# Neighbour sums by row gathers instead of a count matrix, and two tokens per expert-weight product, in a fused graph and mixture kernel

### What is the reference?

```python
xn = layernorm(x)
h = layernorm(xn) * gamma + beta
summed = segment_sum(h[src], dst)                # 21250 edges, 1250 nodes
mean = summed / maximum(count(dst), 1)
gnn = relu(mean @ W_l.T + b_l + h @ W_r.T) + xn
q, k, v = relu(xn @ Wq.T), relu(xn @ Wk.T), xn @ Wv.T    # 16 heads of 32
mix = (q . (v k) / (q . sum(k) + 1e-15)) @ proj.T + proj_b
x1 = x + gnn + mix
y = layernorm(x1)
# product keys: 8 heads, top 16 of 256 + 256 scores, top 16 of the sums
fs, fi = topk(...)                               # fi = i0 + i1, below 512
out = x1 + sum over heads and ranks of gelu(y . down[fi]) * softmax(fs) * up[fi]
```

### What was edited?

Stage 1 stores each tile of P to a tensor `products` in device memory, through two buffers. In stage 2 there is no count matrix. Chunks have 128 edges, in groups of six. For each chunk POOL copies one column of source indices to a slot and issues an indirect DMA that gathers 128 rows of 512 float32 (256 KB) from `products` into one of six row slots; DVE makes the one-hot of the destinations (float32, 128 x 128, three chunks in one operation); PE multiplies it with the rows in two float32 products of 256 and 257 columns, the last column being ones, which gives the degree. DVE divides by the degree and adds R directly from PSUM. The transposes of counts, the copies of ACT and the products with P are gone, and the centring of the query weights lies between tiles. In stage 3 one product serves two tokens: the stationary operand has the 64 low-bit one-hots of tokens t and t+63, the moving one has 16 columns, and the high and low parts of the weights are two products that accumulate; of the result the blocks that pair a token with itself are used. DVE multiplies them with the gelu directly from PSUM, without ACT's copy.

```diff
-    NC = edge_cols.shape[1] // 2
+    E = 128
+    NC = dst_cols.shape[1]
     CH = NC // 2
-    AB = 418
-    AW = 3 * AB
+    AW = 1254
...
-    GC = 4
+    GC = 6
+    GC_SHIFT = 10
+    GC_INVERSE = -(-2 ** GC_SHIFT // GC)
     GROUPS_MAX = -(-NC // GC)
-    RING = 2
+    HC = GC // 2
...
     LO, HI = 64, 8
-    TP = 126
...
+        products = nc.dram_tensor("products", [N, D], F32)
...
+        rows = arena[:, 0:GC * (D + 1)].rearrange("p (u c) -> p u c", u=GC)
+        P = arena[0:T, 15240:16264].rearrange("p (u c) -> p u c", u=2)
+        icol = arena[:, 18824:18824 + NC + GROUPS_MAX * GC].bitcast(U32)
+        D1 = arena[:, 17288:17288 + GC * E].rearrange("p (u n) -> p u n", u=GC)
...
+        Lh_flat = arena[:, 13056:17152].bitcast(F16)
+        Lh = Lh_flat.rearrange("p (a q t) -> p a q t", a=2, t=64)
+        iotaL = arena[:, 17152:19200].bitcast(F16).rearrange("p (q t) -> p q t", t=64)
+        Hh = arena[:, 19200:20736].bitcast(F16).rearrange("p (s q a t) -> p s q a t", s=3, q=HI, a=2)
...
+        W_out = ps[:, 5:7, :].rearrange("p b (q a j g) -> p (b q) a j g", a=2, j=4, g=2)
...
+            with sp.Fori(0, NT // 2) as i2:
+                for u in range(2):
+                    sp.wait_ge(p_out, i2 * 2 + (u + 1))
+                    sp.dma_start(products[ds((i2 * 2 + u) * T, T), :], P[:, u, :]).then_inc(p_stored[u], 16)
...
+            pool.wait_ge(pads_ready, 1)
+            for u in range(2):
+                pool.wait_ge(p_stored[u], 16 * (NT // 2) + 1)
+            pool.wait_ge(bounds_ready, 1)
+
+            def gather(m):
+                first = pool.value_load(bounds[0:1, 0, ds(m, 1)], min_val=0, max_val=NC)
+                groups = pool.value_load(bounds[0:1, 1, ds(m, 1)], min_val=0, max_val=GROUPS_MAX)
+                before = pool.value_load(bounds[0:1, 2, ds(m, 1)], min_val=0, max_val=GROUPS_MAX * NT)
+                with pool.Fori(0, groups) as n:
+                    k = before + n
+                    for u in range(GC):
+                        pool.wait_ge(slots_free, k * GC + (u + 2))
+                        nc.gpsimd.tensor_copy(islot[:, u:u + 1], icol[:, ds(first + n * GC + u, 1)])\
+                            .then_inc(index_step, 1)
+                        pool.wait_ge(index_step, k * GC + (u + 1))
+                        pool.sem_inc(sums_open, 1)
+                        nc.gpsimd.indirect_dma_start(
+                            rows[:, u, 0:D], None, products[:, :],
+                            bass.IndirectOffsetOnAxis(ap=islot[:, u:u + 1], axis=0)).then_inc(rows_loaded[u], 16)
+
+            with pool.Fori(0, NT) as m:
+                gather(m)
 
...
                 act.wait_ge(mm_ready, i * 5 + 1)
-                nc.scalar.activation(P[:, ds(i, 1), :], ps[0:T, 2:3, :], ACT.Copy).then_inc(p_out, 1)
+                act.wait_ge(p_stored[u], (i - u) * 8 + 1)
+                nc.scalar.activation(P[:, u, :], ps[0:T, 2, :], ACT.Copy).then_inc(p_out, 1)
...
-                act.wait_ge(A_ready, m + 1)
-                act.wait_ge(AT_ps, m * 3 + 1)
-                act.wait_ge(degree_ready, m + 1)
-                nc.scalar.activation(As[:, :].rearrange("p (b a) -> p b a", b=3), ps[0:T, 0:3, 0:AB], ACT.Copy,
-                                     accum_out=cnt[:, 0:1]).then_inc(A_out, 1)
-                if p is not None:
-                    mean_and_projection(p)
-                counts_out(m, 0)
-                counts_out(m, 1)
+            def iteration2(m, p):
                 act.wait_ge(den_ps, m + 1)
                 act.wait_ge(pin_ready, m + 1)
                 nc.scalar.activation(den, ps[:, 6, 0:4 * T].rearrange("p (g t) -> p g t", g=4), ACT.Copy,
                                      bias=EPS_DEN).then_inc(den_out, 1)
-                counts_out(m, 2)
-
-            tiles(act, iteration2, lambda: mean_and_projection(NT - 1))
+
+            tiles(act, iteration2, lambda: None)
...
-            def expert_weights_out(p):
-                for b in range(2):
-                    act.wait_ge(W_ps, p * 2 + (b + 1))
-                    c = min(64, T - 64 * b)
-                    nc.scalar.activation(W0[:, 64 * b:64 * b + c, :],
-                                         ps[:, 5 + b, 0:8 * c].rearrange("p (t j) -> p t j", j=8)[:, :, 0:4],
-                                         ACT.Copy, scale=1.0 / WSCALE).then_inc(W0_ready, 1)
...
                 with dve.Fori(0, groups) as n:
                     k = before + n
-                    slot = k % RING
-                    for u in range(GC):
-                        if u % 2 == 0:
-                            dve.wait_ge(onehots_free, k * 2 + (u // 2 + 1))
-                        nc.vector.tensor_scalar(S1[:, ds(slot, 1), u, :].rearrange("p a n -> p (a n)"), iotaN[0:T, :],
-                                                ecol[:, ds(first + n * GC + u, 1)], None, ALU.is_equal)
-                        last = nc.vector.tensor_scalar(D1[:, ds(slot, 1), u, 0:T].rearrange("p a n -> p (a n)"),
-                                                       iotaN[0:T, ds(m * T, T)], ecol[:, ds(first + n * GC + (u + NC), 1)],
-                                                       None, ALU.is_equal)
-                        if u % 2:
-                            last.then_inc(onehots_ready, 1)
-
-            def attend(p):
-                dve.wait_ge(A_out, p + 2)
-                dve.wait_ge(mean_out, p + 1)
-                nc.vector.tensor_scalar(cnt[:, 1:2], cnt[:, 0:1], 1.0, None, ALU.max).then_inc(dve_step, 1)
-                dve.wait_ge(dve_step, 1)
-                nc.vector.reciprocal(cnt[:, 1:2], cnt[:, 1:2]).then_inc(degree_ready, 1)
-                dve.wait_ge(den_out, p + 1)
+                    for half in range(2):
+                        dve.wait_ge(slots_free, k * GC + (HC * half + HC + 1))
+                        nc.vector.tensor_tensor(
+                            D1[:, HC * half:HC * half + HC, :],
+                            iotaN[:, ds(m * T, E)].unsqueeze(1).to_broadcast([E, HC, E]),
+                            ecol[:, ds(first + n * GC + HC * half, HC)].unsqueeze(2).to_broadcast([E, HC, E]),
+                            ALU.is_equal).then_inc(onehots_ready, 1)
+
+            def add_neighbours(p, k):
+                dve.wait_ge(agg_ready, p + 1)
+                nc.vector.tensor_scalar(cnt[:, 0:1], ps[0:T, 0, HD:HD + 1], 1.0, None, ALU.max).then_inc(dve_step, 1)
+                dve.wait_ge(dve_step, k + 1)
+                nc.vector.reciprocal(cnt[:, 1:2], cnt[:, 0:1]).then_inc(dve_step, 1)
+                dve.wait_ge(dve_step, k + 2)
+                for b, c in ((7, 0), (0, HD)):
+                    last = nc.vector.scalar_tensor_tensor(
+                        out=gnn[:, c:c + HD].unsqueeze(1), in0=ps[0:T, b:b + 1, 0:HD], scalar=cnt[:, 1:2],
+                        in1=R[:, ds(p, 1), c:c + HD], op0=ALU.mult, op1=ALU.add)
+                last.then_inc(mean_out, 1)
+                dve.wait_ge(mean_out, p + 2)
+                nc.vector.scalar_tensor_tensor(out=gnn[:, :].unsqueeze(1), in0=gnn[:, :].unsqueeze(1), scalar=0.0,
+                                               in1=xs[:, ds(p, 1), :], op0=ALU.max, op1=ALU.add).then_inc(dve_step, 1)
+
+            def attend(m, k):
+                dve.wait_ge(den_out, m + 1)
                 nc.vector.reciprocal(den, den).then_inc(dve_step, 1)
-                dve.wait_ge(dve_step, 2)
-                nc.vector.tensor_tensor(pin, qT[:, :, ds(p * T, T)], den, ALU.mult)\
+                dve.wait_ge(dve_step, k + 1)
+                nc.vector.tensor_tensor(pin, qT[:, :, ds(m * T, T)], den, ALU.mult)\
                     .then_inc(pin_ready, 1)
 
-            def sum_up(q, k=2):
-                dve.wait_ge(mean_out, q + 2)
-                nc.vector.tensor_tensor(gnn[:, :].unsqueeze(1), meanS.unsqueeze(1), R[:, ds(q, 1), :], ALU.add)\
+            def sum_up(p, k):
+                dve.wait_ge(proj_ready, p + 1)
+                nc.vector.tensor_tensor(xs[:, ds(p, 1), :], gnn[:, :].unsqueeze(1), ps[0:T, 5:6, :], ALU.add)\
+                    .then_inc(x1_ready, 1)
+                dve.wait_ge(x1_ready, p + 2)
+                dve.sem_inc(scores_seen, 1)
+                nc.vector.bn_stats(bn[:, 0, :], xs[:, ds(p, 1), :].rearrange("p a d -> p (a d)")).then_inc(dve_step, 1)
+                dve.wait_ge(dve_step, k + 1)
+                nc.vector.bn_aggr(mv[:, 0, :], bn[:, 0, :]).then_inc(dve_step, 1)
+                dve.wait_ge(dve_step, k + 2)
+                nc.vector.tensor_scalar(x1rstd[:, ds(p, 1)], mv[:, 0, 1:2], EPS, None, ALU.add)
+                nc.vector.tensor_copy(x1mean[:, ds(p, 1)], mv[:, 0, 0:1]).then_inc(yvar_ready, 1)
+
+            def iteration2(m, p):
+                onehots(m)
+                sum_up(p, 0)
+                attend(m, 2)
+                add_neighbours(m, 3)
+                clear_steps(6)
+
+            def means_of_weights():
+                dve.wait_ge(ffn_loaded, 16 * 5)
+                for j in range(4):
```

(229 more changed lines are left out.)

100 lines of the change are left out of this document (39 added, 61 removed).

### What does the profiler show before the change?

How to read it: one execution, slowest core, us unless ns; L and a number is a source line. 1 busy time by engine, 2 the same in 40 slices (tenths; PEclk the granted TensorE clock), 3 DMA queues, 4 the chain that set the end, 5 groups by cost and what they waited for, 6 DMA issues and landing times.

```text
span 1183.9 us, 19783 instructions
## 1 busy us (share of the span) xinstructions
PE 1056.8 (89%) x6162; PEld 706.3 (60%) x6163; DVE 874.9 (74%) x3020; ACT 345.7 (29%) x688; POOL 200.5 (17%) x263
## 2 busy tenths in 40 slices
PE   2989999989999999999899898989898989897707
PEld 1556565655555555546467676767676767675505
DVE  2433232168777777677989999999999999999991
ACT  0111211011111111124552626353536353526020
POOL 3022121000000000013331313131313231222000
PEclk9989999989999999999987878787878787878556
DMA  7500000130000000000000000000000000000000
GB/s 222 149 1 0 0 0 0 46 133 1 0 0 0 0 0 0 0 1 1 1 1 10 1 3 5 3 6 0 9 0 9 0 9 0 9 1 9 1 9 10
DMA packets 5925, 19.17 MB, mean 16 GB/s; under 512 B 469, under 2 KB 1223, under 8 KB 4485
## 3 DMA queue, kind: packets, MB, share of 16 engines
q1 hardware_dynamic: 4945, 17.97, 4.6%
q10 hardware_dynamic: 948, 0.79, 0.3%
HBM read 16.19 MB, written 2.56 MB: 16 GB/s over the span
## 4 chain that ended last, share of the span: by engine, by line
PE 78%; DVE 10%; issue 6%; ACT 3%; DMA 2%; POOL 1%; SPq 0%; ACTq 0%; POOLq 0%; DVEq 0%
PE ps L1179 13%; PE ps L1269 11%; PE ps L1109 10%; PE ps L1024 10%; PE ps L1122 7%; PE ps L1214 6%; PE ps L1277 3%; PE ps L1049 3%; PE ps L1130 3%; PE ps L1234 2%; PE ps L1223 2%; DMA xs<-in_x 2%; DVE arena L912 2%; PE ps L1203 1%; ACT arena L499 1%
## 5 line engine op out<-in xcount | busy, mean ns | idle before, releaser
L1179 PE MATMUL ps<-wbig,xnT 128*125 128x512 f32 x320 | 173.0, 690 | 2.7 <-ACT xnT L452 2.7
L1269 PE MATMUL ps<-arena 128*64 128x8 f16 x2500 | 148.0, 261 | 13.7 <-issue 8.2
L747 DVE TENSOR_SCALAR arena<-iotaN,ecol 125x1254 f16 x200 | 109.6, 548 | 66.9 <-PE ps L1109 40.0
L1269 PEld LDWEIGHTS ps<-arena 128*64 128x64 f16 x2500 | 147.1, 213 | 19.2 <-issue 12.1
L1109 PE MATMUL ps<-arena 125*125 x600 | 117.8, 347 | 9.6 <-issue 7.9
L1179 PEld LDWEIGHTS ps<-wbig,xnT 128*125 128x125 f32 x320 | 69.7, 225 | 88.5 <-issue 85.7
L1214 PE MATMUL ps<-knT,side 128*125 128x256 f32 x320 | 89.9, 430 | 25.9 <-ACT side L473 25.9
L1109 PEld LDWEIGHTS ps<-arena 125*125 x600 | 81.7, 137 | 45.8 <-issue 25.7
L1214 PEld LDWEIGHTS ps<-knT,side 128*125 128x125 f32 x320 | 66.0, 212 | 44.4 <-issue 27.9
L1122 PE MATMUL ps<-arena,side 125*125 125x512 f32 x200 | 88.5, 597 | 0.7 <-ACT side L428 0.7
L328 POOL TENSOR_TENSOR side<-side 128x500 f32<-128x500 f32 x40 | 55.7, 1393 | 190.1 <-ACT side L473 190.1
(11 more groups left out here) (212 smaller groups left out, 1716.0 us busy)
## 6 DMA issues: line engine op xcount, KB each, us to landing
wbig<-in_w_first SPq DMA_DIRECT2D x5, 1024.0 KB, 20.1
wbig<-in_w_ffn SPq DMA_DIRECT2D x5, 1024.0 KB, 9.1
out<-gnn SPq DMA_DIRECT2D x10, 250.0 KB
xs<-in_x SPq DMA_DIRECT2D x1, 2000.0 KB
projT<-in_w_proj SPq DMA_DIRECT2D x1, 1024.0 KB, 16.7
up<-in_e_up SPq DMA_DIRECT2D x1, 1024.0 KB, 17.4
xs<-in_x SPq DMA_DIRECT2D x2, 250.0 KB
arena<-in_keys ACTq DMA_DIRECT2D x1, 256.0 KB, 13.3
```

What stands on the lines that cost most here:

```text
L747: nc.vector.tensor_scalar(S1[:, ds(slot, 1), u, :].rearrange("p a n -> p (a n)"), iotaN[0:T, :], ecol[:, ds(first + n * GC + u, 1)], None, ...
L1179: nc.tensor.matmul(ps[0:T, j % 2, :], yT[:, k, :], WqT[:, j, k, :], start=(k == 0), stop=False)
L1269: last = nc.tensor.matmul(ps[64 * g:64 * g + 64, 5 + t // 64, 8 * (t % 64):8 * (t % 64) + 8], Lh[:, :, t], Hh[:, 0:2, g:HI:2, t], start=Tr ...
```

### What were the times without the change?

| | |
|---|---|
| time, median of 3 runs | 1177.61 us (1177.32 to 1185.31) |
| profiled execution, time | 1185.7 us |
| its span | 1183.9 us |
| PE busy | 1056.8 us, 89% |
| PE weight loads busy | 706.3 us, 60% |
| DVE busy | 874.9 us, 74% |
| ACT busy | 345.7 us, 29% |
| POOL busy | 200.5 us, 17% |
| mean granted clock of PE | 0.87 |
| chain that ended last | PE 78%, DVE 10%, issue 6% |

### What did the forecast say?

PE was taken to bound stage 2 and DVE stage 3: 1178 us, less 40 for stage 2 tiles, plus 5 for stored P and first gathers, less 3 for centring, less 12 for stage 3, about 1130 us; range 1085 to 1190.

### What happened to the run time?

Change in run time: +9.0%.

The changed kernel takes 1284.68 us (1284.2 to 1292.52) against 1178.64 us before: a ratio of 1.090, 95% interval 1.085 to 1.095. It is slower by 106 us; the forecast was 1130 us.

A forecast was written before the change was run, and what follows sets the result against it.

The forecast's parts named there:

- The count products and the products of the transposed counts go, and PE needs 22 us a tile instead of 28.5: Stage 2, PE: about 18 chunks of 0.95 us, 17 us a tile, plus about 5 us that stay, need 22 us.
- the prediction wanted 38 us (40, less 5, plus 3): Stage 2: tiles save 40 us, less 5 for stored P and first gathers, plus 3 for centring.
- The transfer is no limit: 0.78 us for 256 KB at 338 GB/s: Stage 2 gathers: a chunk's 256 KB take 0.78 us, less than PE's 0.95 us.
- POOL needs 1.2 to 1.4 us for copy, wait and issue, hence 24.5 us a tile: Stage 2, POOL: an estimate no row prices, 22 to 25 us a tile, taken as 24.5, saving 4 us a tile.
- A rate gives the time of a tile: Stage 2: POOL's estimated 1.2 to 1.4 us per gather was turned directly into 22 to 25 us a tile.
- Centring moved between the tiles gives a few us: Stage 2: moving the centring between tiles gains a few us, 3 in the sum.
- Stage 3 gives 12 us: DVE bounds it, and only its waits can be won: Stage 3: DVE busy 239.8 of 250 us; waits on PE and ACT give 1 to 2 us a tile, 12 in all.
- The strongest way to the other side: Stage 2: POOL needs about 1.8 us a gather, 32 us a tile, ending near 1210 us; slower by over 1%: 0.14.

### Why was the prediction wrong?

The prediction said 1130 us; the changed kernel took 1284.7 us. **The main cause is the rate at which POOL issues gathers: one every 1.98 us instead of the 1.2 to 1.4 us that the prediction guessed, most of the excess being a wait of each gather for the index copy made just ahead of it.** With the same 180 gathers and copies (and one more copy per tile), but each copy made one chunk earlier, the kernel took 1201.7 us: 83 us of the loss are this wait. That is still 72 us above the forecast at a rate inside the guess, so a second step failed too: a tile takes longer than its 18 gathers at that rate.

The first expert-weight product starts when stages 1 and 2 have let stage 3 begin, so its time shows what each piece costs there:

| kernel | first such product, us | difference |
|---|---|---|
| before | 618.6 | |
| changed, with six gathers in all | 581.3 | -37.3 to before |
| changed, gathers without copies, the same six sets of rows each time | 623.5 | +42.2: the gathers |
| changed, copies one chunk ahead | 650.4 | +26.9: the copies |
| changed | 733.6 | +83.2: the wait for the copy just made |

The pieces were taken away one after the other; in another order the shares could differ, and the copy one chunk ahead has one free slot less.

Step by step:

- *The count products and the products of the transposed counts go, and PE needs 22 us a tile instead of 28.5.* Nearly right. With six gathers in all instead of 180, a product of 256 columns took 0.44 us at a granted clock of 1.00, a chunk 0.87 us, and a tile 23.3 us: the chunks less than predicted (15.6 against 17 us), the rest more (7.7 against 5). So even with the rows always there, the first expert-weight product starts only 37 us earlier; the prediction wanted 38 us (40, less 5, plus 3) with the gathers' cost included.
- *The transfer is no limit: 0.78 us for 256 KB at 338 GB/s.* Right. With rows of 1 KB instead of 2 KB the kernel took 1278.7 us, 6 us less, and POOL's cycle stayed 1.98 us. Whether the bytes hold gathers back that come every 1.25 us stays open; the 16 DMA engines were 69% busy at 192 GB/s there (431 to 444 us).
- *POOL needs 1.2 to 1.4 us for copy, wait and issue, hence 24.5 us a tile.* Wrong; this is the step that failed, and it rested on no row: the term was mis-sized, at 24.5 us where the tile took 38.8. The parts are 0.97 us for the gather, 0.2 for the copy and 0.81 of idle time between them; 18 times 1.98 is 35.6 us, some 3 us of loading loop bounds and of longer copies and gathers come on top. What in the completion of so small a copy takes the 0.81 us is not shown. The kernel reaches the guessed rate with the copy one chunk ahead (1.32 us) or away (1.25 us), and even that gave tiles of 30.0 and 28.0 us.
- *A rate gives the time of a tile.* That, too, was too simple. While PE does the denominators and the projection and waits for new one-hots, it frees no slot, so with bare gathers POOL stood idle for 4 us a tile (3.96 us before the gather at 427.99 us), then fed PE at 1.25 us a chunk when PE could take one every 0.87.
- *Centring moved between the tiles gives a few us.* Partly wrong. The means of the weights, 8.9 us on DVE, now hold up the one-hots of the next tile: that tile took 46.4 us (399.84 to 446.20) against 38.8, and POOL stood idle for 8.21 us, its six slots full, until PE had one-hots again. With six gathers in all the same tile still took 34.3 us against 23.3. In the kernel before, the same work left its tile at 29.6 us (258.40 to 288.01) against 28.5.
- *Stage 3 gives 12 us: DVE bounds it, and only its waits can be won.* Right. Put into the kernel before alone, this part gave 12.5 us (1166.6 against 1179.2, ratio 0.989, interval 0.987 to 0.991). DVE's wait for ACT's spread codes fell from 10.4 to 1.5 us in six tiles; ACT, which before waited 127.4 us in all for the expert-weight products to copy their result, no longer does. A tile went from 60.2 to 58.5 us, inside the 1 to 2 us forecast. The products fell from 14.8 to 11.9 us a tile, inside the 7.5 to 15 us forecast.

The rows of the two long waits of POOL, first with bare gathers, then in the changed kernel beside the DVE work ahead of it:

```profile
427.99 0.94 POOL L339 DMA_INDIRECT arena<-products,islot  x1 [3.96 <-PE ps L1118]
```

```profile
402.49 8.87 DVE L800 TENSOR_REDUCE wmean<-wbig 128x8 f32<-128x2048 f32 x4 [0.30 <-DVE gnn L767]
417.52 0.18 POOL L335 COPY islot<-arena 128x1 uint32 x1 [8.21 <-PE ps L1118]
```

The strongest way to the other side, as the prediction had it, was the right one with too small a price: 1.8 us a gather and 1210 us. It measured 1.98 us and 1284.7. The price alone doesn't make the difference: 18 times 1.98 us a tile, put into the prediction's sum, gives an estimate of 1239 us. Most of the other 45 us lies in tiles that are longer than their 18 gathers; nine of them took 40.0 us on average (245.05 to 605.16 us).

The Trainium skill says on the page "DMA: Bandwidth & Descriptors", section "SWDGE vs HWDGE vs iDMA", that for transfers issued from GpSimd, indirect ones too, a core of that engine computes the descriptors in software. The traces fit that: the gather took POOL 0.97 us, with 2 KB or with 1 KB in each of its 128 rows.

### What carries over to other kernels?

Price a chain of dependent small steps on the issuing engine before the bytes or the products: here a copy of 128 numbers cost 0.2 us as work and 0.8 us as a wait of the next instruction, 18 times a tile. Take index copies off that chain by making them at least one gather ahead. Then compare the rate of the gathers with what they replace: here bare gathers, at least 1.25 us each against the 0.87 us that PE needs for a chunk, gave tiles of 28.0 us against 28.5 with the count matrix, so nearly all that PE saved was spent on waiting for rows.

### What did the runs show of the hardware?

An indirect gather of 128 rows of 2 KB mostly held POOL for 0.95 to 0.97 us, at times 1.3 us, and landed 3.4 us after its issue (median). Gathers with nothing between them came every 1.25 us, at times every 1.6 us. A gather behind the copy that it needs started 0.81 us after the copy's end; behind a copy that it didn't need, 0.15 us after it.

In stage 3 a load of 64 float16 columns with a product of 8 columns came every 0.06 us, one of 128 columns with a product of 16 every 0.09 us, and neither depended much on the granted clock. The windows of the expert-weight products, before and then changed, first at 2.4 GHz and then at 1.2 GHz (or nearly):

```profile
920.30:924.00 3.70, 3.70 (x66) 3.70 (x66) 3.70 (x13) 3.67 (x9) 0.93 (x2) 1.00 0.00 0
924.00:934.00 10.00, 10.00 (x176) 10.00 (x175) 10.00 (x46) 0.39 (x2) 0.00 (x0) 0.51 0.00 0
```

```profile
909.60:913.00 3.40, 3.40 (x38) 3.40 (x38) 3.40 (x16) 2.53 (x5) 0.78 (x2) 1.00 0.00 0
913.00:921.00 8.00, 8.00 (x88) 8.00 (x88) 8.00 (x35) 0.00 (x0) 0.00 (x0) 0.52 0.00 0
```

That is 56 and 57 ns before, 89 and 91 ns after, at clocks of 1.00 and about 0.5. So half as many products of twice the width cost 0.8 of the time, not half.

The Trainium skill's page "TensorE: Matmul & The Clock Gate", section "LDWEIGHTS (loading the stationary operand)", gives the load's time in ns as the columns divided by 1.2; by estimates from it that is 53 ns for 64 columns and 107 ns for 128. The first agrees with the 56 to 59 ns of a pair of load and product here; for 128 columns the whole pair took 89 to 95 ns, less than the page's load alone, and the measurement decides. Why the wider load is faster than that is not shown.
